# Second layer in even iterations: three slots of 456 columns instead of three or two of 512

### What is the reference?

```python
# x: (8, 192, 128, 128), float32
x = x + _L0_conv_ref(_gn(x), w_qkv, w_dw, w_proj, temperature)   # 1x1 conv, depthwise 3x3, channel attention, 1x1 conv
x = x + _L1_conv_ref(_gn(x), m0..m3, b0..b3, f0..f2)

# _L1_conv_ref, for lower (xq - 0.5) and upper (xq + 0.5), each pixel by itself, parameters per channel:
for i in range(4):                       # filters 1, 3, 3, 3, 1
    logits = einsum('cof,cfn->con', softplus(ms[i]), logits) + bs[i]
    if i < 3:
        logits = logits + tanh(fs[i]) * tanh(logits)
sign = -sign(lower + upper)
likelihood = maximum(abs(sigmoid(sign * upper) - sigmoid(sign * lower)), 1e-6)
```

### Which lines change?

Every iteration now has three slots of 456 columns; the last slot of the last iteration holds 440 columns of data and is computed at 456. The two scratch tensors hold the first and the second half of an image instead of alternating chunks, so the first layer's stores are of 1024 columns for 128 of the channels. The last iteration of a group loads and stores its third slot by transfers of its own.

```diff
-SLOTS = (3, 3, 3, 3, 2, 2)
-NIT = len(SLOTS)
...
-TW = 3 * HALF
-REG = 6 * HALF
+NIT = 6
+SW = 456
+LASTW = NPX // 2 - 17 * SW
+TW = 3 * SW
+REG = NIT * SW
+XFERS = [4] * (NIT - 1) + [6]
...
-            def x1_store(b, ra, rb, j, s, oa=yxa, ob=yxb):
+            def x1_store(b, ra, rb, j, s, half, oa=yxa, ob=yxb):
+                col = [(2 * j + s) * BLK + (h * HALF - half * HPX) for h in range(2)]
...
-                for h in range(2):
-                    sp.dma_start(x1_rep[h][at(ra, CA), :, c],
-                                 oa[:, s, h * HALF:h * HALF + HALF].unsqueeze(1).broadcast_to([CA, 3, HALF])).then_inc(x1_stored[s], 16)
+                sp.dma_start(x1_rep[half][at(ra, CA), :, at(col[0], BLK)],
+                             oa[:, s, :].unsqueeze(1).broadcast_to([CA, 3, BLK])).then_inc(x1_stored[s], 16)
...
             def load_xr(row, it):
...
+                    if it < NIT - 1:
+                        src = bass.AP(x1_dram[h].tensor, off, [[HPX, 64], [REG, 3], [1, SW]])
+                        sp.dma_start(xr[p, it % 3, :], src).then_inc(xr_loaded[it % 3], 16)
+                    else:
+                        src = bass.AP(x1_dram[h].tensor, off, [[HPX, 64], [REG, 2], [1, SW]])
+                        sp.dma_start(xr[p, it % 3, 0:2 * SW], src).then_inc(xr_loaded[it % 3], 16)
+                        src = bass.AP(x1_dram[h].tensor, start_of(row * (3 * HPX) + (it * SW + 2 * REG)), [[HPX, 64], [1, LASTW]])
+                        sp.dma_start(xr[p, it % 3, 2 * SW:2 * SW + LASTW], src).then_inc(xr_loaded[it % 3], 16)
...
-                nc.scalar.activation(slots(t2b[:, side, :], ch), ps[:, PB:PB + ch, :], ACT.Tanh,
+                nc.scalar.activation(slots(t2b[:, side, :]), ps[:, PB:PB + 3, 0:SW], ACT.Tanh,
...
-                    gp, ch = w
-                    if i < ch:
-                        for r in range(2):
-                            last = mm(ps[64 * r:64 * r + 64, PA + i, :], w1[64 * r:64 * r + 64, gp, :],
-                                      t0b[64 * r:64 * r + 64, side, i * HALF:i * HALF + HALF])
+                    gp = w
+                    for r in range(2):
+                        last = mm(ps[64 * r:64 * r + 64, PA + i, 0:SW], w1[64 * r:64 * r + 64, gp, :],
+                                  t0b[64 * r:64 * r + 64, side, i * SW:i * SW + SW])
...
-                nc.vector.scalar_tensor_tensor(out=slots(zb[:, side, par, :], ch), in0=slots(xr[:, xs, :], ch), scalar=cur[:, gp, K_A1:K_A1 + 1],
-                                               in1=ps[:, PA:PA + ch, :], op0=ALU.mult, op1=ALU.add).then_inc(z1_done, 1)
+                nc.vector.scalar_tensor_tensor(out=slots(zb[:, side, par, :]), in0=slots(xr[:, xs, :]), scalar=cur[:, gp, K_A1:K_A1 + 1],
+                                               in1=ps[:, PA:PA + 3, 0:SW], op0=ALU.mult, op1=ALU.add).then_inc(z1_done, 1)
...
-                nc.vector.tensor_scalar(nl[:, :], ps[:, PC, :], cur[:, w[0], K_C3:K_C3 + 1], -1.0, ALU.add, ALU.mult).then_inc(nl_done, 1)
+                nc.vector.tensor_scalar(nl[:, :], ps[:, PC, 0:SW], cur[:, w, K_C3:K_C3 + 1], -1.0, ALU.add, ALU.mult).then_inc(nl_done, 1)
```

More of the change, by code:

```diff
@@ L44 @@
 LASTROW = ROWS - G
-SLOTS = (3, 3, 3, 3, 2, 2)
-NIT = len(SLOTS)
-STORES = [4 if ch == 3 else 8 for ch in SLOTS]
-STORED_BY = [16 * sum(STORES[i % 2:i:2]) for i in range(NIT)]
-STORED = 16 * sum(STORES[0::2])
-TW = 3 * HALF
-REG = 6 * HALF
+NIT = 6
[4 more added lines that the diff above has]
+XFERS = [4] * (NIT - 1) + [6]
+XFER_BY = [16 * sum(XFERS[i % 2:i:2]) for i in range(NIT)]
+XFER = [16 * sum(XFERS[0::2]), 16 * sum(XFERS[1::2])]
 HPX = NPX // 2
@@ L149, in build @@
         zb = sb1("zb", [GP, 2, 2, TW])
[L150 to L156, removed]
+        nl = sb1("nl", [GP, SW])
+        hl = sb1("hl", [GP, 2, 2, SW])
+        neq = sb1("neq", [GP, 2, SW])
+        sig = sb1("sig", [GP, 2, SW])
+        dif = sb1("dif", [GP, SW])
+        lik = sb1("lik", [GP, SW])
+        res = sb1("res", [GP, 2, SW])
         K_S0, K_O0, K_W1, K_A1, K_C1, K_C2, K_C3, K_F1, K_MF, K_M2, K_MM = 0, 1, 3, 6, 7, 9, 11, 13, 14, 15, 18
@@ L231, in groups, with xr_count, slots @@
             group(NG - 1, 1)
+        def xr_count(gi, it):
+            return gi * (96 if it % 3 == 2 else 64) + (32 if it < 3 else 96 if it == NIT - 1 else 64)
         def place(gi, gp, it):
             if it < 0:
-                return None if isinstance(gi, int) and gi == 0 else (1 - gp, SLOTS[it + NIT])
+                return None if isinstance(gi, int) and gi == 0 else 1 - gp
             if it >= NIT:
-                return None if isinstance(gi, int) and gi == NG - 1 else (1 - gp, SLOTS[it - NIT])
-            return gp, SLOTS[it]
+                return None if isinstance(gi, int) and gi == NG - 1 else 1 - gp
+            return gp
         def bodies(gi):
             return range(NIT + 6 if isinstance(gi, int) and gi == NG - 1 else NIT)
-        def slots(ap, ch):
-            return ap[:, 0:ch * HALF].rearrange("p (a n) -> p a n", n=HALF)
+        def slots(ap):
+            return ap.rearrange("p (a n) -> p a n", n=SW)
         @block.sync
@@ L358, in image, with turn @@
                 pa, pb = row_of(b, -C), row_of(b, CA - C)
-                def turn(j, s, jp, sp_, last=False):
+                def turn(j, s, jp, sp_, half=0, last=False):
                     if not (isinstance(j, int) and j == 0):
@@ L371, in turn @@
                         if has_y:
-                            x1_store(b - 1, pa, pb, jp, sp_)
+                            x1_store(b - 1, pa, pb, jp, sp_, half)
+                M = HB // 2
                 turn(0, 0, None, None)
                 turn(0, 1, 0, 0)
-                with sp.Fori(1, HB - 1) as j:
+                with sp.Fori(1, M) as j:
                     turn(j, 0, j - 1, 1)
                     turn(j, 1, j, 0)
-                turn(HB - 1, 0, HB - 2, 1)
-                turn(HB - 1, 1, HB - 1, 0, True)
+                turn(M, 0, M - 1, 1)
+                turn(M, 1, M, 0, 1)
+                with sp.Fori(M + 1, HB - 1) as j:
+                    turn(j, 0, j - 1, 1, 1)
+                    turn(j, 1, j, 0, 1)
+                turn(HB - 1, 0, HB - 2, 1, 1)
+                turn(HB - 1, 1, HB - 1, 0, 1, True)
                 if has_y:
-                    x1_store(b - 1, pa, pb, HB - 1, 1)
+                    x1_store(b - 1, pa, pb, HB - 1, 1, 1)
                     x1_complete(b - 1)
@@ L393, in _ @@
             proj_load(NB - 1, ra, rb, 0, 1, True)
[L394 to L397, removed]
+            M = HB // 2
+            for half, j0, j1 in ((0, 1, M + 1), (1, M + 1, HB)):
+                with sp.Fori(j0, j1) as j:
+                    for s in range(2):
+                        proj_load(NB - 1, ra, rb, j, s, True)
+                        x1_store(NB - 1, ra, rb, j - 1, s, half, sxa, sxb)
             for s in range(2):
-                x1_store(NB - 1, ra, rb, HB - 1, s, sxa, sxb)
+                x1_store(NB - 1, ra, rb, HB - 1, s, 1, sxa, sxb)
             x1_complete(NB - 1)
@@ L413, in _, with start_of @@
             sp.wait_ge(l1_zeroed, 5)
+            def start_of(off):
+                return off if isinstance(off, int) else sp.snap(off)
             def load_xr(row, it):
-                ch, s = SLOTS[it], it % 3
-                off = row * (3 * HPX) + it * HALF
-                off = off if isinstance(off, int) else sp.snap(off)
+                off = start_of(row * (3 * HPX) + it * SW)
                 for h in range(2):
-                    src = bass.AP(x1_dram[h].tensor, off, [[HPX, 64], [REG, ch], [1, HALF]])
-                    sp.dma_start(xr[64 * h:64 * h + 64, s, 0:ch * HALF], src).then_inc(xr_loaded[s], 16)
+                    p = slice(64 * h, 64 * h + 64)
+                    if it < NIT - 1:
[6 more added lines that the diff above has]
+                        sp.dma_start(xr[p, it % 3, 2 * SW:2 * SW + LASTW], src).then_inc(xr_loaded[it % 3], 16)
@@ L424, in load_xd @@
             def load_xd(row, it, s):
                 for h in range(2):
[L427 to L431, removed]
+                    if it < NIT - 1:
+                        for r, n in ((0, 16), (16, 5)):
+                            off = start_of(row * (3 * HPX) + (r * 3 * HPX + it * SW))
+                            src = bass.AP(x1_dram[1 - h].tensor, off, [[3 * HPX, n], [HPX + REG, 3], [1, SW]])
+                            sp.dma_start(xd[64 * h + 3 * r:64 * h + 3 * (r + n), s, :], src).then_inc(xd_loaded[s], 16)
+                    else:
+                        for i in range(3):
+                            w = SW if i < 2 else LASTW
+                            off = start_of(row * (3 * HPX) + (i * REG + it * SW))
+                            src = bass.AP(x1_dram[1 - h].tensor, off, [[3 * HPX, G], [1, w]])
+                            sp.dma_start(xd[64 * h + i:64 * h + 3 * G:3, s, 0:w], src).then_inc(xd_loaded[s], 16)
@@ L433, in store @@
             def store(row, it, s):
```

(97 more changed lines are left out.)

43 lines of the change are left out of this document (16 added, 27 removed).

### What does the profiler show before the change?

One profiled execution on the slowest core, in us unless ns is written; L12 is line 12 of the kernel. 1 busy time (PEld: TensorE's weight loads), 2 busy tenths in 40 slices (PEclk: granted clock), 3 DMA queues, 4 the chain that ended last, 5 costly groups with the idle time before them and its releaser, 6 DMA issues. The chain is left out here.

```text
span 10702.6 us, 203457 instructions
## 1 busy us (share of the span) xinstructions
PE 9893.9 (92%) x68912; PEld 4593.8 (43%) x68912; DVE 9124.0 (85%) x8728; ACT 6208.5 (58%) x6368; POOL 1489.5 (14%) x1275
## 2 busy tenths in 40 slices
PE   6999989899899998998983999999999999999999
PEld 3544444444444444444441434433433334334434
DVE  7878878788787787886864999999999999999998
ACT  2433333343333343333330888888888888888888
POOL 0000000000000000000000223332333233323333
PEclk9999999999999999999996999999999999999999
DMA  3235455455454554554446344444444444444443
GB/s 100 71 95 160 136 140 154 124 159 158 124 152 132 143 164 118 162 151 116 130 127 222 103 113 111 111 109 112 111 111 113 113 111 111 110 112 111 112 112 103
DMA packets 749845, 1344.83 MB, mean 126 GB/s; under 512 B 112696, under 2 KB 180664, under 8 KB 749008
## 3 DMA queue, kind: packets, MB, share of 16 engines
q1 hardware_dynamic: 747280, 1335.30, 46.0%
q10 hardware_dynamic: 1792, 0.01, 0.0%
q0 software_dynamic: 64, 0.07, 0.0%
HBM read 830.40 MB, written 504.57 MB: 125 GB/s over the span
## 5 line engine op out<-in xcount | busy, mean ns | idle before, releaser
L1184 DVE SCALAR_TENSOR_TENSOR acc<-pbuf,dwc,acc 128x1024 f32<-128x1024 f32 x3072 | 3716.6, 1278 | 742.5 <-ACT acc L638 738.7
L776 PE MATMUL ps<-t0b,w 64*64 64x512 f32 x9472 | 2224.5, 595 | 359.0 <-DVE zb L1362 155.3
L776 PE MATMUL ps<-zb,w 64*64 64x512 f32 x9472 | 2214.0, 592 | 0.0
L776 PE MATMUL ps<-zb,w3h 64*64 64x512 f32 x9472 | 2208.0, 595 | 0.0
L776 PE MATMUL ps<-t2b,w3t 64*64 64x512 f32 x9472 | 2196.9, 592 | 0.0
L1369 DVE SCALAR_TENSOR_TENSOR zb<-t1b,cur,zb 128x1536 f32<-128x1536 f32 (+1 forms) x888 | 1716.7, 1933 | 0.2 <-ACT t1b L717 0.2
L1362 DVE SCALAR_TENSOR_TENSOR zb<-xr,cur,ps 128x1536 f32<-128x1536 f32 (+1 forms) x888 | 1448.2, 1631 | 263.7 <-PE ps L776 249.9
L725 ACT ACTIVATE t2b<-ps,cur 128x1536 f32<-128x1536 f32 (+1 forms) x888 | 1241.5, 1398 | 628.0 <-PE ps L776 617.4
L708 ACT ACTIVATE t0b<-xr,cur 128x1536 f32<-128x1536 f32 (+1 forms) x888 | 1344.5, 1514 | 72.4 <-POOL w3t L529 72.4
L776 PEld LDWEIGHTS ps<-t0b,w 64*64 64x64 f32 x9472 | 726.1, 132 | 1526.8 <-issue 1483.3
L717 ACT ACTIVATE t1b<-zb,cur 128x1536 f32<-128x1536 f32 (+1 forms) x888 | 1263.9, 1423 | 8.9 <-DVE zb L1362 8.9
(11 more groups left out here) (164 smaller groups left out, 10450.1 us busy)
## 6 DMA issues: line engine op xcount, KB each, us to landing
xr<-x_scratch SPq DMA_DIRECT2D x592, 384.0 KB, 5.1
x_scratch<-yxa SPq DMA_DIRECT2D x224, 768.0 KB, 4.9
x_scratch<-yxb SPq DMA_DIRECT2D x224, 384.0 KB, 6.6
xd<-x_scratch SPq DMA_DIRECT2D x888, 96.0 KB
xr<-x_scratch SPq DMA_DIRECT2D x296, 256.0 KB, 3.8
sxa<-in_x_dram SPq DMA_DIRECT2D x128, 512.0 KB, 5.1
v_scratch<-acc SPq DMA_DIRECT2D x512, 128.0 KB, 2.5
yxa<-in_x_dram SPq DMA_DIRECT2D x128, 512.0 KB, 6.1
```

What stands on the lines that cost most here:

```text
L776: return nc.tensor.matmul(o, l, r, start=start, stop=stop, **kw)
L1184: nc.vector.scalar_tensor_tensor(out=a, in0=pbuf[:, s, t, dy:dy + RB, dx:dx + W], scalar=dwc[:, t, tap:tap + 1], in1=a, op0=ALU.mult, op1= ...
```

### What were the times without the change?

| | before |
|---|---|
| time, median of 3 runs | 10705.87 us (10703.11 to 10706.02) |
| profiled execution, its time | 10704.72 us |
| profiled execution, span | 10702.6 us |
| TensorE matmul busy | 9893.9 us (92%) |
| VectorE busy | 9124.0 us (85%) |
| ScalarE busy | 6208.5 us (58%) |
| GpSimd busy | 1489.5 us (14%) |
| DMA | mean 126 GB/s, 1344.83 MB |

### Did it help?

Change in run time: -3.0%.

The changed kernel took 10380.55 us (median of 4 runs, 10375.4 to 10391.02) against 10704.49 us (4 runs, 10700.52 to 10706.02): ratio 0.9699, 95% interval 0.9682 to 0.9716, 323.9 us less.

What follows compares the result with a forecast made beforehand. VectorE was taken to bound the second layer's wide iterations, waiting for TensorE where widths change. Even iterations of 10.08 us make 60.5 us a group, 4.2 us less, times 74 is 313 us: 10390 us, range 10350 to 10445.

Steps and rivals of the forecast that it cites:

- VectorE bounds the wide iterations, and in the narrow ones it waits for TensorE: Second layer before: VectorE took 11.16 us per three-slot iteration without idle; z1 of a two-slot iteration waited 0.51 us for TensorE.
- 1.8 us of removed work a group, about 130 us of the gain: Second layer: five narrow VectorE operations, six times a group, over 456 columns instead of 512, save about 1.8 us a group.
- TensorE kept up in the wide iterations, so no new wait: Second layer: TensorE kept up in wide iterations and shrinks in proportion to columns, so no new wait was expected.
- 10.08 us an iteration, 60.5 us a group: Second layer: 11.16 us an even three-slot iteration minus 1.08 gives 10.08 us, 60.5 us a group, 4.2 us less.
- The rest is vanished waits: Second layer: of 4.2 us saved a group, what remains beyond about 1.8 us of removed work is VectorE's vanished waits.
- The first layer: about nothing; the transfers hide: First layer's stores, longer and fewer, gain about nothing; the last iteration's shorter runs and two more issues hide in their lead.
- The way to the other side: Second layer: transfers or issue hold each iteration at 11.16 us, 4955 us instead of 4790, kernel 10870 us; slower given 0.03.

Runs made afterwards that it cites:

- the four even kernels with two groups a turn: Changed kernel, 10380.55 us; the same with finishing operations at 512 columns, 10372.47; with dif at 128 columns, 10339.33; with GpSimd's dif and lik at 16 columns, 10371.78.

### Why was the prediction right, and where it was not?

The forecast was 10390 us, 10350 to 10445; measured were 10380.55 us. The direction, the size and the place of the gain held. Some steps of the sum did not, and their errors cancelled.

Some names first. An iteration handles slots of columns; for each of two sides VectorE runs two wide operations, z1 (one input in PSUM) and h1 (both in SBUF), and then finishes the iteration with five narrow ones (nl, two hl, neq, res). TensorE's stages are called a, b, ch and ct, ScalarE's t0, t1, t2 and the sigmoids, GpSimd's operations dif and lik. Six iterations make a group, and the loop takes two groups in a turn.

**The main cause.** The gain is the evenness of the iterations. The changed kernel with all nine finishing operations (VectorE's five, two sigmoids, dif and lik) put back to 512 columns, so that only the even slots of 456 remain, took 10372.47 us, as little as the changed kernel itself. It works on two levels. Before, VectorE set the pace of the wide iterations, with h1 held up by GpSimd: taking the hold away alone brought 10703.66 us to 10565.68 us, and cutting the finishing operations alone brought 10702.34 us to 10560.94 us, about 140 us by either way. There the uneven kernel met a floor: TensorE has 83 to 85% of the chain of waits in both. The two cuts were not tried together. Even iterations lie under that floor: the four even kernels with two groups a turn took 10339 to 10381 us, about 180 to 220 us less. Their iterations, away from the jump of the loop, take 9.75 to 9.80 us on average, and there the round of TensorE and ScalarE and the work of VectorE stand level.

How mixed widths cost TensorE time is argued from the timelines, not isolated by a run: stages of different iterations run side by side and a pass of 512 columns came every 0.43 us, whether one stage was under way or two. Counting the longer stage of each pair, a group of 3, 3, 3, 3, 2, 2 slots has 18 slots in stages a and ch and 17 in b and ct; 35 slots x 2 sides x 2 passes x 0.43 = 60.2 us. After, 36 slots x 4 x 0.38 = 54.7 us. By this estimate the uneven layout needs 5.5 us more of TensorE a group; the kernels with GpSimd's operations cut to 16 columns, 10565.68 and 10371.78 us, lie 194 / 74 = 2.6 us a group apart, in part since in the even kernel TensorE waits for ScalarE in each round and pays more at the jumps.

**"VectorE bounds the wide iterations, and in the narrow ones it waits for TensorE": right.** The kernel before has VectorE's operations one after another in its chain of waits through the wide iterations, and gained from shorter ones.

**"1.8 us of removed work a group, about 130 us of the gain": wrong for the changed kernel.** This is the step that failed. The five narrow operations each got 57 ns shorter, as forecast (739 to 682 ns), but putting them back cost nothing. The removed columns are worth 141 us only where VectorE sets the pace, in the kernel before; the price of an operation was read from rows in which it was on the path, and the change left it level with the round of TensorE and ScalarE. With the operations back at 512 columns an iteration between the jumps took 9.78 us instead of 9.73, 0.05 us for 0.29 us of work.

**"TensorE kept up in the wide iterations, so no new wait": wrong.** An iteration is now a round of TensorE (4.88 us) and ScalarE's t2, t1, sigmoid and t0, together 9.73 us. With GpSimd's operations cut to 16 columns, h1 fell from 1.85 to 1.64 us on average and the kernel still took 10371.78 us. TensorE also waits longer at the jump back of the loop: a turn of two groups took about 121.0 us (from a z1 at 6433.22 us to the one at 6554.24 us), where twelve iterations of 9.73 make 116.8, so 4.3 us go there, and ten groups a turn instead of two took off 3.2 us for each turn saved, 91 us for 28 turns, against 46 us for the same cut of turns in the kernel before.

**"10.08 us an iteration, 60.5 us a group": right in the sum, wrong in the terms.** The iteration took 9.73 us, because the second h1 fell to 2.04 us instead of 2.62 and more: 0.17 us were its fewer columns, and the rest came from a shift of h1 ahead of GpSimd's lik, of which the forecast had allowed 0.09 us. That is 6 x 0.35 = 2.1 us a group better than forecast; the jumps gave back 4.3 / 2 = 2.15 us a group. So a group in the loop took 121.0 / 2 = 60.5 us, the forecast's figure by chance; with the start and the end of the layer it is 60.9 us over all 74.

**"The rest is vanished waits", 2.4 us a group: wrong.** VectorE's waits for TensorE before a z1 fell only from 98.6 us to 73.1 us in 2000 us, from about 3.2 to 2.2 us a group: those of the narrow iterations went, and those at the jump of the loop grew (the longest from 1.9 to 5.2 us). As much again came from the hold of GpSimd on h1, which went from 3.7 us a group to about 2.5.

**"The first layer: about nothing; the transfers hide": right as far as it goes.** The end of the first layer moved by 2.5 us, and the only wait for a transfer among the groups is 4.7 us in 2000, of res for xd. But the slack went: SyncE's queue waited for a free buffer for 116.9 us of 2000 before and for 1.1 us after.

**The way to the other side**, each iteration held at 11.16 us by something that does not shrink with the columns, did not come about: the iteration fell to 9.73 us.

### What carries over to other kernels?

In a software pipeline whose stages run side by side on one engine, equal iterations can be worth more than the work they save: here 3, 3, 3, 3, 2, 2 slots of 512 columns met a floor of about 10563 us, and six times three slots of 456, nearly the same columns in all, took 10380.55 us. The likely reason, argued and not isolated, is that a short stage beside a long one is paid as a long one. Before the time of an operation is booked as gain, look whether it stays in the chain of waits after the change, and at how far the next engine is from being the limit; here VectorE, TensorE and ScalarE were all busy for 86% or more of the second layer, and shortening the first soon meets the others. When three engines are this close, a jump of the loop is worth a look too: with ten groups a turn the changed kernel came down from 10380.55 to 10289.69 us.

### What did the runs show of the hardware?

An operation of VectorE with both inputs in SBUF (h1) and GpSimd's two-input operations held each other up, and the order of their starts decided who paid: h1 lasted 2.62 us and lik 1.27 with lik 0.26 us ahead (slots of 512 columns), h1 2.04 and lik 2.38 with h1 0.68 us ahead (slots of 456), and h1 1.64 us with next to no work on GpSimd. In the second case dif, GpSimd's operation ahead of lik, had 0.60 us left when h1 started, which is where h1's 0.40 us go. z1, which has one input in PSUM, lasted 1.64 us beside a running dif. The Trainium skill says the same in "SBUF — State Buffer", section "Who interferes with whom": a VectorE instruction with two SBUF inputs contends with a GpSimd instruction that reads SBUF, and "Issue order, not op shape, decides who blocks." The trace agrees: 2.62 against 2.04 us for h1, and 1.27 against 2.38 us for lik.

At the jump back of the second layer's loop, with 2 x 512 recorded matmuls in its body before and 2 x 576 after, TensorE had a gap for which the profile names no other engine: up to 1.21 us in the kernel before, 1.67 to 4.15 us in the changed one. Behind two of the longer ones (2.69 and 3.21 us) the granted clock was 0.58 over 3.5 us and 0.52 over 6 us, close to the lower of TensorE's two levels, 1.2 GHz instead of 2.4; behind one of 1.84 us it was 1.00. Fewer turns of the loop saved 3.2 us a turn in the changed kernel and 1.6 us in the kernel before: these are totals, of the gap and the slow passes together. Why the gap itself is longer in the changed kernel was not settled. The Trainium skill, "Runtime: NRT & Kernel Launch", section "Instruction fetch mechanics", says that a taken branch to a page that is not at hand makes the engine fetch it by DMA before it goes on. No run here shows the fetch as the cause, only that fewer jumps cost less.
